# Attention, retention and experts in one kernel: the weight splits cut in parts, and the order of the last two batches' work

### Which function is being tuned?

```python
x = x + xattn(layernorm(x), ctx_1024, mask)   # 16 heads, 4096 keys, masked softmax
x = x + retention(layernorm(x))               # 4 heads, rotary q and k, decay mask, RMS norm, silu gate, Wo
# mixture of 8 experts, all computed, weighted:
g = softmax(x @ gate_w + gate_b); w = g * (g >= 0.1); w = w / sum(w)
x = x + sum(w[:, e] * (x @ expert_w[e] + expert_b[e]) for e in range(8))
```

### What was edited?

The retention, gate and expert splits on GpSimd are cut: the low parts of the retention weights and of each half of the experts are made in two instructions each instead of one. Between the two retention instructions GpSimd waits until VectorE has cut the maxima of stage 5, then within the first half of the experts for stage 6, and then for the first batch's attention tokens. TensorE waits for the retention weights alone before it projects, and for all of the weights before the first logits.

In the tail, the variances of the second batch's retention come before the first batch's gate logits on VectorE, and its norm and gate come before the first batch's gate weights. TensorE turns `y` of tiles 2 and 3 and makes their output projections earlier. Gate weights are turned two tiles at a time, the biases of two tiles are made in one bank and added by one instruction in the middle of the experts, and the first expert reads `x2` in place of `x_in`. Three transposes and one output projection have banks of their own. The diff, cut:

```diff
 TURNS = [("at", 0), ("at", 1), ("n2", 0), ("n2", 1), ("at", 2), ("at", 3), ("qk", 0), ("n2", 2), ("qk", 1),
-         ("n2", 3), ("qk", 2), ("qk", 3), ("y", 0), ("y", 1), ("n3", 0), ("n3", 1), ("w", 0),
-         ("y", 2), ("y", 3), ("w", 1), ("n3", 2), ("n3", 3), ("w", 2)]
-
-SIDES = [("ro", 0), ("ro", 1), ("logit", 0), ("logit", 1), ("bias", 0), ("ro", 2), ("ro", 3), ("bias", 1),
-         ("logit", 2), ("logit", 3), ("bias", 2), ("bias", 3)]
+         ("n2", 3), ("qk", 2), ("qk", 3), ("y", 0), ("y", 1), ("n3", 0), ("n3", 1),
+         ("y", 2), ("y", 3), ("w", 0), ("n3", 2), ("n3", 3), ("w", 2)]
+
+SIDES = [("ro", 0), ("ro", 1), ("logit", 0), ("logit", 1), ("ro", 2), ("ro", 3), ("bias", 0),
+         ("logit", 2), ("logit", 3), ("bias", 1)]
...
-            def split_late():
+            def split_late(after):
 
                 pool.wait_ge(s["ret_loaded"], 16)
                 pool.tensor_copy(ret_high[:, :, :], w_ret[:, :, :]).then_inc(s["split"], 1)
                 pool.wait_ge(s["split"], 1)
-                pool.tensor_tensor(ret_low[:, :, :], w_ret[:, :, :], ret_high[:, :, :].bitcast(F32), ALU.subtract).then_inc(s["split"], 1)
+
+                def ret_rest(c):
+                    pool.tensor_tensor(ret_low[:, c, :], w_ret[:, c, :], ret_high[:, c, :].bitcast(F32), ALU.subtract).then_inc(s["split"], 1)
+
+                def exp_whole(c):
+                    pool.tensor_copy(exp_high[:, c, :, :], w_exp[c]).then_inc(s["split"], 1)
+                    pool.wait_ge(s["split"], SPLIT_EXPERT[c])
+
+                def exp_rest(c, i):
+                    some = slice(i * NE // 2, (i + 1) * NE // 2)
+                    pool.tensor_tensor(exp_low[c][:, some, :], w_exp[c][:, some, :], exp_high[:, c, some, :].bitcast(F32), ALU.subtract
+                                       ).then_inc(s["split"], 1)
+
+                ret_rest(0)
+                after(0)
+                ret_rest(1)
                 pool.wait_ge(s["late_loaded"], 16 * LATE_LOADS)
                 pool.tensor_copy(gate_high[:, :, :], w_gate[:, :, :]).then_inc(s["split"], 1)
-                pool.wait_ge(s["split"], 3)
+                pool.wait_ge(s["split"], SPLIT_RET + 1)
                 pool.tensor_tensor(gate_low[:, :, :], w_gate[:, :, :], gate_high[:, :, :].bitcast(F32), ALU.subtract).then_inc(s["split"], 1)
                 pool.wait_ge(s["experts_loaded"], 32)
-                for c in range(KIN):
-                    pool.tensor_copy(exp_high[:, c, :, :], w_exp[c]).then_inc(s["split"], 1)
-                    pool.wait_ge(s["split"], 5 + 2 * c)
-                    pool.tensor_tensor(exp_low[c][:, :, :], w_exp[c], exp_high[:, c, :, :].bitcast(F32), ALU.subtract).then_inc(s["split"], 1)
+                exp_whole(0)
+                exp_rest(0, 0)
+                after(1)
+                exp_rest(0, 1)
+                exp_whole(1)
+                exp_rest(1, 0)
+                after(2)
+                exp_rest(1, 1)
+
+            def between_cuts(i):
+
+                if i < 2:
+                    pool.wait_ge(*only.at("max_cut", 6 + i))
+                else:
+                    pool.wait_ge(s["at_ready"], QT)
...
-                split_late()
+                split_late(between_cuts)
...
                 def logits(t):
+                    pe.wait_ge(s["split"], SPLIT_ALL)
...
+                    turn("w", t, bank[0:NE, TB, :], nwts[:, t:t + QT, :].rearrange("p t e -> p (t e)"), QT, NE)
+
+                def biases(b):
+                    taken("w", QT * b)
+                    out = side("bias", b)
+                    for i in range(QT):
+                        mm = pe.matmul(out[:, i * D:(i + 1) * D], wT[:, QT * b + i, :], b_exp[:, :], start=True, stop=True, skip_group_check=True)
+                    mm.then_inc(s["side_ready"], 1)
...
                 pair(0, 1)
                 pair(0, 2)
+                turn_y(2)
+                turn_y(3)
+                pair(0, 3)
+                retention_out(2)
+                retention_out(3)
                 turn_weights(0)
-                pair(0, 3)
-                turn_y(2)
+                pair(1, 0)
                 biases(0)
-                turn_y(3)
-                retention_out(2)
-                pair(1, 0, (0,))
-                retention_out(3)
-                turn_weights(1)
-                pair(1, 0, (1,))
-                biases(1)
                 pair(1, 1)
                 pair(1, 2)
                 turn_xn("n3", 2)
@@ -1246,11 +1277,10 @@
                 logits(3)
                 pair(2, 1)
                 pair(2, 2)
+                pair(2, 3)
                 turn_weights(2)
-                biases(2)
-                pair(2, 3)
                 pair(3, 0)
-                biases(3)
+                biases(1)
                 pair(3, 1)
                 pair(3, 2)
                 last_two()
...
-                        dve.scalar_tensor_tensor(x_in[:, t, :], src, nwts[:, t, e:e + 1], x_in[:, t, :], ALU.mult, ALU.add).then_inc(s["pair_read"], 1)
+                        dve.scalar_tensor_tensor(x_in[:, t, :], src, nwts[:, t, e:e + 1], x_in[:, t, :] if e else x2[:, t, :], ALU.mult, ALU.add).then_inc(s["pair_read"], 1)
                         dve.wait_ge(s["pair_read"], t * NE + e + 1)
 
-                def add_biases(t):
-                    n_ = SIDE_AT["bias", t] + 1
+                def add_biases(b):
+                    n_ = SIDE_AT["bias", b] + 1
+                    both = x_in[:, QT * b:QT * (b + 1), :].rearrange("p t c -> p (t c)")
                     dve.wait_ge(s["side_ready"], n_)
-                    dve.tensor_tensor(x_in[:, t, :], x2[:, t, :], bank[:, SIDE, 0:D], ALU.add).then_inc(s["side_taken"], 1)
+                    dve.tensor_tensor(both, both, bank[:, SIDE, :], ALU.add).then_inc(s["side_taken"], 1)
...
+                variances(0)
                 norm_and_gate(0)
                 dve.wait_ge(s["rope_ready"], TT)
                 gate_product(TT - 1)
@@ -2043,25 +2079,25 @@
                 second_stream(0, [lambda: None, lambda: decay_weights(RH + 2), lambda: decay_weights(RH + 3)])
                 take_low("n3", 0)
                 take_low("n3", 1)
+                variances(1)
                 gate_logits(0)
+                norm_and_gate(1)
                 gate_weights(0)
-                norm_and_gate(1)
+                add_experts(0, range(0, 6))
+                second_stream(1, [lambda e=e: add_experts(1, [e]) for e in (0, 1)], lambda: add_experts(0, range(6, NE)))
                 add_biases(0)
-                add_experts(0, range(0, 4))
-                second_stream(1, [lambda e=e: add_experts(0, [e]) for e in (4, 5, 6)])
-                add_experts(0, [NE - 1])
+                add_experts(1, range(2, 4))
+                take_low("n3", 2)
+                add_experts(1, range(4, 5))
+                take_low("n3", 3)
+                add_experts(1, range(5, 7))
+                gate_logits(1)
+                add_experts(1, range(7, NE))
+                gate_weights(1)
+                add_experts(2, range(NE))
+                add_experts(3, range(0, 1))
                 add_biases(1)
-                add_experts(1, range(0, 2))
-                take_low("n3", 2)
-                add_experts(1, range(2, 4))
-                take_low("n3", 3)
-                gate_logits(1)
-                add_experts(1, range(4, 6))
-                gate_weights(1)
-                add_experts(1, range(6, NE))
-                for t in (2, 3):
-                    add_biases(t)
-                    add_experts(t, range(NE))
+                add_experts(3, range(1, NE))
```

More of the change, by code:

```diff
@@ L133 @@
 LATE_LOADS = 7
-SPLITS = ["ret", "gate", "exp0", "exp1"]
+SPLIT_RET = 3
+SPLIT_EXPERT = (6, 9)
+SPLIT_ALL = 11
 PER = {"k_ready": 8, "k_hi": 4, "k_rest": 4, "k_taken": 4, "k_mid": 4, "k_cut": 4, "v_ready": NVP + 2, "v_evac": NVP + 2,
@@ L162, in turn_bank @@
     n = TURN_AT[kind, t]
-    return n % 2 if n < TWO_BANKS else TB
+    return OTHER_BANK.get((kind, t), TB) if n >= TWO_BANKS else n % 2
 def side_bank(kind, t):
-    return RET_BANKS[0] if (kind, t) == ("ro", 1) else SIDE
+    return {("ro", 1): RET_BANKS[0], ("ro", 3): RET_BANKS[3]}.get((kind, t), SIDE)
 PAIR_BANKS = (5, 6, 1, 7)
 RET_BANKS = (1, 7, 3, 4)
+OTHER_BANK = {("y", 1): RET_BANKS[1], ("y", 3): RET_BANKS[2], ("n3", 3): RET_BANKS[2]}
 def ret_place(t, h):
@@ L496, in write_out @@
                     sp.wait_ge(s["pair_read"], NE * (t + 1))
+                    sp.wait_ge(s["side_taken"], SIDE_AT["bias", t // QT] + 1)
                     sp.dma_start(a["out"][t * P:(t + 1) * P, :], x_in[:, t, :]).then_inc(s["out_written"], 16)
@@ L743, in _ @@
                 stream_and_bias()
-                split_late()
+                split_late(lambda i: None)
                 late_roots()
@@ L1001, in turn @@
                 assert TURNS[len(turns)] == (kind, t)
-                before = len(turns) - 1 if len(turns) < TWO_BANKS else len(turns)
```

(24 more changed lines are left out.)

### What does the profiler show before the change?

How to read it: one execution, slowest core, us unless ns; L and a number is a source line. 1 busy time by engine, 2 the same in 40 slices (tenths; PEclk the granted TensorE clock), 3 DMA queues, 4 the chain that set the end, 5 groups by cost and what they waited for, 6 DMA issues and landing times.

```text
span 220.1 us, 5923 instructions
## 1 busy us (share of the span) xinstructions
PE 202.3 (92%) x2452; PEld 136.4 (62%) x2452; DVE 146.7 (67%) x291; ACT 108.4 (49%) x231; POOL 67.6 (31%) x64
## 2 busy tenths in 40 slices
PE   8898998899999999969979999989999997999990
PEld 8466654464667666625646665667888885767570
DVE  3484579985782948896898345678755526596792
ACT  2225756595783858845868973423263240211000
POOL 8317967090450500999920010010030103010000
PEclk9999999999999999996999999999999999999999
DMA  6979683354097670920000000000000000000001
GB/s 186 284 200 303 214 228 84 99 146 119 3 225 157 216 289 4 300 87 4 1 4 3 3 3 0 0 4 0 0 0 3 0 1 0 3 1 25 27 27 30
DMA packets 15794, 18.07 MB, mean 82 GB/s; under 512 B 2640, under 2 KB 14864, under 8 KB 15760
## 3 DMA queue, kind: packets, MB, share of 16 engines
q1 hardware_dynamic: 14464, 17.28, 26.8%
q10 hardware_dynamic: 1296, 0.34, 0.8%
HBM read 9.79 MB, written 0.52 MB: 47 GB/s over the span
## 4 chain that ended last, share of the span: by engine, by line
PE 70%; DVE 13%; DMA 4%; issue 3%; ACT 3%; SPq 3%; POOL 0%; DVEq 0%; ACTq 0%
PE bank L861 10%; PE bank L956 10%; PE bank L938 10%; DVE cneg L1788 4%; PE bank L818 4%; PE bank L804 4%; PE bank L1006 3%; PE bank L1157 3%; PE bank L1045 3%; DMA ctxT<-in_ctxT 3%; PE bank L1049 3%; PE bank L1177 3%; PE bank L1046 2%; DVE mpart L1813 2%; PE bank L1179 2%
## 5 line engine op out<-in xcount | busy, mean ns | idle before, releaser
L1788 DVE TENSOR_REDUCE cneg<-bank 128x1 f32<-128x896 f32 x64 | 67.6, 1088 | 24.8 <-PE bank L861 24.8
L1466 ACT ACTIVATE prob<-bank 128x512 f32<-128x512 f32 x112 | 64.3, 600 | 17.6 <-PE bank L938 16.3
L938 PE MATMUL bank<-qstack,kstack 100*32 100x256 bf16 x896 | 44.3, 276 | 0.9 <-ACT prob L1466 0.5
L861 PE MATMUL bank<-kstack,qstack 97*32 97x448 bf16 x512 | 37.6, 361 | 3.6 <-DVE cneg L1788 1.9
L938 PEld LDWEIGHTS bank<-qstack,kstack 100*32 100x32 bf16 x896 | 24.0, 97 | 19.8 <-ACT prob L1466 3.1
L956 PE MATMUL bank<-prob,vals 128*32 128x256 f32 x448 | 35.2, 386 | 0.0
L596 POOL TENSOR_TENSOR nw<-nw,halves 128x2 f32<-128x2 f32 (+1 forms) x10 | 8.2, 824 | 85.6 <-DVE nw L1671 59.8
L861 PEld LDWEIGHTS bank<-kstack,qstack 97*32 97x32 bf16 x512 | 12.5, 97 | 11.4 <-DVE cneg L1788 5.7
L2022 DVE SCALAR_TENSOR_TENSOR x_in<-bank,nwts,x_in 128x256 f32<-128x256 f32 x32 | 15.5, 483 | 1.1
L956 PEld LDWEIGHTS bank<-prob,vals 128*32 128x32 f32 x448 | 12.8, 110 | 4.6 <-issue 3.0
L804 PE MATMUL bank<-ctxT,wk 128*128 128x448 f32 x32 | 13.8, 555 | 0.9 <-DMA ctxT<-in_ctxT 0.9
(11 more groups left out here) (175 smaller groups left out, 325.4 us busy)
## 6 DMA issues: line engine op xcount, KB each, us to landing
kstack<-kpart SPq DMA_DIRECT2D x21, 224.0 KB
w_late<-in_w_ret SPq DMA_DIRECT2D x1, 1536.0 KB, 6.4
mask_all<-in_mask SPq DMA_DIRECT2D x2, 512.0 KB, 4.2
ctxT<-in_w_exp SPq DMA_DIRECT2D x1, 1024.0 KB, 5.3
kpart<-in_w_exp SPq DMA_DIRECT2D x1, 1024.0 KB, 9.1
ctxT<-in_ctxT SPq DMA_DIRECT2D x2, 448.0 KB, 5.4
ctxT<-in_ctxT SPq DMA_DIRECT2D x1, 896.0 KB, 8.0
qstack<-acc SPq DMA_DIRECT2D x12, 64.0 KB, 3.4
```

The lines of the kernel that those rows point to most:

```text
L861: mm = pe.matmul(out[j4:j4 + COLS, :], qstack[0:MROW + 1, h, b, qt * P + j4:qt * P + j4 + COLS], kstack[0:MROW + 1, b, h, half_ * HC:(half ...
L938: mm = pe.matmul(out[j4:j4 + COLS, hh * NQ:(hh + 1) * NQ], kstack[0:KROWS, b, h, kt * P + j4:kt * P + j4 + COLS], qstack[0:KROWS, h, b, :] ...
L1466: act.activation(prob[:, n % PROBS, :], bank[:, c.score_bank(u, jj), :], ACT.Exp).then_inc(c["prob_ready"], 1)
L1788: dve.tensor_reduce(cneg[:, st % 2, i:i + 1], bank[:, pair:pair + 2, 0:HC], AXXY, ALU.max, negate=True).then_inc(c["max_read"], 1)
```

### How fast was the old version?

| | before |
|---|---|
| time, median of 3 runs | 223.57 us (222.64 to 225.8) |
| the profiled execution: its time, its span | 221.97 us, 220.1 us |
| PE busy | 202.3 us, 92% |
| DVE busy | 146.7 us, 67% |
| ACT busy | 108.4 us, 49% |
| POOL busy | 67.6 us, 31% |
| mean granted TensorE clock | 0.992 |

### Faster or slower?

Faster: a run takes 5.1% less time than it did.

| | before | after |
|---|---|---|
| time, median of 4 runs | 223.1 us (221.7 to 225.8) | 211.4 us (210.3 to 212.3) |
| ratio after to before, 95% interval | | 0.949 (0.941 to 0.958) |
| the profiled execution: time, span | 221.97 us, 220.1 us | 210.32 us, 208.4 us |
| PE busy | 202.3 us, 92% | 197.4 us, 95% |
| DVE busy | 146.7 us, 67% | 141.2 us, 68% |

The account below looks back on a forecast made before the run. TensorE was taken to bound the kernel, so only its idle time and slow clock could be won: 4.46 + 0.5 + 1.30 + 0.3 = 6.6 us, from 223.57 to 217.0 us, range 214.6 to 219.3 us.

Parts of the forecast that it names:

- The step on the casts: Last attention stages: GpSimd subtractions hold two casts of the maxima (3.34, 1.81 us); freeing them gives 1.83 + 1.64 + 0.99 = 4.46 us.
- the term of 1.83 us: At the first cast: TensorE ran dry for 4.00 - 2.17 = 1.83 us, which should go.
- The second cast's term: At the second cast: 0.99 us of TensorE idle should go, and some 0.5 us of wait for the reductions behind it.
- The step that the casts would meet an idle GpSimd: Half the retention subtraction, about 3.37 us, ends at 94.6, just as the cast comes; the second cast falls into GpSimd's wait.
- The strongest way to the other side: Retention half ends behind the cast, clock still falls, tail only moves its wait: about 2.5 us won, 221.0 us; within 2%: 0.15.
- The step on the norm's order: Tail: second batch's norm some 3 us earlier on VectorE; 1.30 us idle before its first transpose and about 0.3 us bank wait go.
- The step on the biases: Tail: joined biases save VectorE little that TensorE feels; no term in the sum.

### Why was the prediction wrong?

The direction was right and the size was not: 217.0 us was forecast, with 214.6 us as the lowest, and 211.4 us was measured. (The forecast counts from 223.57 us; with its fourth run the kernel before stands at 223.1 us.) The gain was 11.7 us where the sum said 6.6 us.

**The main cause of the gain** is that two tiny VectorE casts of the maxima are no longer held by GpSimd's subtractions. With the splits changed alone, and the tail as before, the kernel took 215.1 us beside 222.7 us: 7.6 us, or 3.3% of the whole 5.1%. The casts went from 3.34 and 1.81 us to 0.16 us each, TensorE no longer ran dry, and its clock no longer fell. The second cause is the tail: with its new order alone the kernel took 218.5 us, 4.2 us or 1.7% less than before. By the medians the sum was 2.6 us too low for each of the two, with 5.0 us for the splits and 1.6 us for the tail. By the traces, of one execution each, the larger part of the error is in the tail, which has 4.55 us of the gain, and another 0.45 us behind it.

**The step on the casts: right mechanism, term too small.** I read the casts as held because each ended as a GpSimd instruction ended. They did so in every run where they were long. I then priced the first one by TensorE's idle time in one stretch, 1.83 us, and 1.64 us of slow clock, 3.47 us together. What it really gave back is the distance between the first and the second cast: 109.58 - 94.66 = 14.92 us before and 104.64 - 94.57 = 10.07 us after, 4.85 us. That is the shortening of the cast itself, 3.34 - 0.16 = 3.18 us, and about the 1.64 us of the clock. So what was too small is the term of 1.83 us, which stood for the 3.18 us. It counted TensorE's idle time from 96 to 100 us alone and left out 0.84 us of it from 92 to 96 us; with that it would have been 2.67 us, still short of the 3.18 us. The second cast's term of 0.99 + 0.5 us measured 1.64 us: 120.17 - 109.58 = 10.59 us to the third cast before, 113.59 - 104.64 = 8.95 us after. Together about 5.0 us were forecast, and 4.85 + 1.64 = 6.5 us were measured; up to the first batch's last norm 6.7 us lie between the traces.

**The step that the casts would meet an idle GpSimd: right, and by the waits.** The strongest way to the other side was that the next piece would hold the cast. With the same pieces and no waits this is what happened: the first cast came within 0.06 us of the border between two pieces, was held by the second one and took 3.48 us, the clock fell twice, to 0.60 and 0.68 in stretches of 4 us, and the kernel took 220.2 us. So the gain stood on the waits, not on the cuts. The sum had the first half of the retention subtraction end at 94.6 us, just as the cast comes, and the kernel after has this too (94.62 and 94.57 us); only the wait keeps the second half from starting there.

**The step on the norm's order: right mechanism, term too small.** I took the idle of 1.30 us before the first transpose of `y` and 0.3 us for the turning bank, 1.6 us together. With the second batch's norm put back behind the gate weights, and TensorE's order with it, the tail was 2.28 us longer: TensorE waited 1.40 us for `y` and then 0.26 us for ScalarE's copy of it, as it had nothing to put between the transposes and the projection that needs their copies. The earlier norm lets a pair of experts stand between them. The other 0.6 us shows in no wait.

**The step on the biases failed.** I held that joining them saves "little that TensorE feels", and looked only at their number. It is their place that counts. Before, each tile's expert sums began with `x2` plus the bias, so the first sum of tile 2 waited for the turn of the gate weights, ScalarE's copy and the product with the biases. It began 2.2 us after the gate weights; VectorE spent 1.0 us of that on two sums of tile 1 and 0.72 us idle. After, the first expert's sum reads `x2` and begins 0.04 us after the weights; the biases come in the middle. With the biases of the second batch put first again, and still joined, the last sum ended 1.77 us later. So a term that stood at nothing was worth about 1.5 us.

The tail's 4.55 us divide at the end of the second batch's gate weights. Up to there it is 205.17 - 177.49 = 27.68 us before and 195.45 - 170.79 = 24.66 us after, 3.02 us less; putting the norm back gives 2.28 us of it. The other 0.7 us, which no run isolates, can lie with the first batch's joined biases and the turns of its weights. From there to the last sum's end it is 10.95 us before and 9.42 us after, 1.53 us less; putting the biases back gives 1.77 us, somewhat more than all of it, as the reversed kernel differs from the kernel before in what VectorE does meanwhile. Another 0.45 us lies behind the last sum. That end, the writing of the output, was between 3.5 and 4.9 us long in the profiles of all kernels here, so I count it as the spread of the profiles and not as a gain.

### What carries over to other kernels?

When a VectorE instruction on a few elements takes microseconds, look for the GpSimd instruction that ends with it, and price the hold by the instruction's whole excess plus the slow clock that follows, not by TensorE's idle in one window. For the first hold of the kernel before this gives 4.82 us where 4.85 us were measured, and with pieces and no waits 5.04 us where the casts lay 15.07 - 10.07 = 5.00 us further apart. With the first cast made by a `tensor_tensor` instead it was too high, 6.6 us where 16.16 - 10.07 = 6.09 us were measured: part of the slow clock fell into time in which TensorE was idle. Cutting the long GpSimd instruction alone did not help here, as the next piece followed at once and held the cast in its place; make GpSimd wait for the short chain, and let it work where VectorE reads PSUM (its reductions took 1.09 us each with and without GpSimd at work). In a chain of sums that starts from a late operand, start with the operand that is there and add the late one in the middle.

### What did the runs show of the hardware that I had not expected?

A VectorE instruction on 8 elements per partition is held for as long as a GpSimd subtraction on 3072 still has to run. A cast that started 0.05 us before the end of a piece took 0.16 us where nothing followed the piece, and one that started 0.06 us before the end took 3.48 us where the next piece followed at once. Every held cast ended within 0.03 us of the end of the subtraction or piece that held it, also where GpSimd's next instruction had already started. So the traces do not show that GpSimd's next instruction goes ahead of one that waits; who wins at a border they leave open. A `tensor_tensor` with both inputs in SBUF is held as long as a copy, 3.34 us.

The same hold cost different amounts of clock, and how dry TensorE had run does not tell how much. The kernel before had 2.17 of 4 us busy and was then granted 0.59 for 4 us, a loss of 1.6 us. The kernel with pieces and no waits had only 1.27 us busy and lost (0.03 + 0.40) x 4 = 1.7 us. The kernel with the `tensor_tensor`, with 1.29 us busy, and the one with the new tail alone, with 2.02 us busy, were granted 0.50, the lower of the clock's two levels (1.2 of 2.4 GHz), for a full 4 us, and between 0.78 and 0.87 in the stretches around it; by the same sum each lost 3.4 us. In the tail TensorE was as dry in the kernel before as in the one with the `tensor_tensor` (2.46 and 2.48 of 4 us busy from 184 to 188 us): the first kept the full clock, the second was granted 0.91 and then 0.66. What decides it stays open. The longer slow clock at the casts cost nothing in the end, because it lay before the second hold, which ended with GpSimd's work in any case: from the first to the third cast it is 25.51 us in both kernels.

The difference shows between executions of one kernel too. Thirteen executions of the kernel before were timed beside the splits alone: nine had a mean granted clock of 0.976 to 0.980 and a median of 223.2 us, and the four from 0.985 on had 221.6 us. The profile that the prediction was read from had 0.992.
